# Second attention layer of an eight-core transformer kernel: copies, reciprocal rows and output splits placed on other engines, first projections in another order

## The chip, the cores and the metric

The kernel runs on the 8 cores of one Trainium2 chip, each core with a program of the same shape and its own data. The time is the device time of the slowest core in microseconds (us). Lower is better.

## What is computed

Four residual blocks follow one another, each closed by a layernorm: an attention layer with rotary positions and a 128-token window, a gated feed-forward layer, a second attention layer with ALiBi distances, and a second gated feed-forward layer. The change lies in the second attention layer, whose reference is:

```
qkv = hidden_states @ w_attn + b_attn
q, k, v = jnp.split(qkv, 3, axis=-1)          # 32 heads of width 16
scores = jnp.einsum('bqhd,bkhd->bhqk', q, k) * (1 / 16)
bias = slopes[:, None, None] * rel[None, :, :]
scores = jnp.where(causal, scores + bias, -jnp.inf)
attn = jax.nn.softmax(scores, axis=-1)
out = jnp.einsum('bhqk,bkhd->bqhd', attn, v).reshape(B, S, HIDDEN)
return out @ w_proj + b_proj
```

The input is 4 sequences of 512 tokens of width 512. Two cores share a sequence; in the second half of the kernel each computes keys and values for all 512 tokens and queries, outputs and the last feed-forward layer for its own 256.

## The kernel before

Every float32 product is made of three TensorE products of split operands (high x high, high x low, low x high). A "split" is a copy to the high part and a subtraction that gives the low part. Engines are programmed apart and meet at semaphores only; within an engine the order is written out by hand, so an instruction that waits holds everything behind it.

The 32 heads are handled in 4 chunks of 8 heads (CH = 4). A chunk is 3 quads of 4 units, 12 units in all; 48 units make the layer. A unit fills one PSUM bank of 128x512 scores. In the first quad of a chunk (units 0 to 3 of 12, the "short" ones) a unit is two heads of 256 keys for the first 128 own tokens; in the other two quads (the "long" ones) it is one head of 512 keys for the other 128.

The main loop of every engine goes over 24 duos d of two units, 2d and 2d+1. Per duo:

- TensorE runs `l1_scores(d + 2)` (line 778, 12 matmuls), then `l1_transposes` of both units (line 792, 8 transposes into the two transpose banks T[0] for even and T[1] for odd units), and in every second duo the 32 matmuls of `l1_pv` (line 818). After the third quad of a chunk it also transposes the reciprocals (`l1_recip_transposes`, line 828) into the free half of the output bank.
- VectorE runs `l1_mask` (line 1514: add the distances, scale, negate, row minimum) two duos ahead and copies the odd unit's transposes from T[1] to SBUF (`l1_pT`, line 1524).
- ScalarE runs `l1_exp` (line 1123) one duo ahead and copies the even unit's transposes from T[0] (its `l1_pT`, recorded under the helper's line 978).

A transposition waits for the exponentials of its unit and for the copy that frees its bank, so the copy of unit 2d must be done before the transposes of unit 2d+2.

At the end of a chunk a chain runs across the engines: VectorE inverts the sums (`l1_recip`, line 1531), ScalarE widens them to rows (`l1_recip_rows`), TensorE transposes the rows (line 828), ScalarE copies them out (`l1_recipT`), VectorE multiplies the outputs by them (`l1_normalise`, line 1540), ScalarE and VectorE split the result (`l1_aT_high`, `l1_aT_low`). For chunks 0 to 2 this happens once for all 256 own tokens, in duos 6c+5 to 6c+7; for the last chunk in two halves.

Before the loop TensorE computes values, keys and queries. The second token half of the keys is computed in the order K_ORDER = (2, 3, 0, 1), since keys 2 and 3 lie in banks 0 and 1, which the first scores use; then queries 0 and 1, then `l1_scores(0)`, which waits for the split keys and the split query 0 (`l1_k_high`, `l1_q_high` on ScalarE; `l1_k_low`, line 1496, and `l1_q_low`, line 1502, on VectorE). ScalarE makes query 1's high parts and VectorE its low parts behind those of query 0. Values 2 and 3 and queries 2 and 3 follow among the first scores; query 2 and 3 are split in duos 0 and 1 of the loop.

GpSimd splits the streamed weights (`split`, lines 370 and 372, in pieces of 128x256) and adds bias rows. Its last split in this layer is that of `down1`; after it GpSimd waits until the layer's end.

The output projection `l1_proj(0, chunks)` for the first 128 own tokens takes 3 matmuls per chunk. Chunks 0 to 2 stand after `l1_pv(10)` and ahead of the last two transposes; chunk 3 behind them. Its result goes to `l1_residual(0)` (line 1551) and a layernorm on VectorE, then to `own_transposes(0)` (line 859) at the start of the last feed-forward layer.

Of the kernel before, what the change touches and what calls it, by code (L numbers as in the profile page):

```python
# [15 lines left out]
P = 128  # L16
# [7 lines left out]
H1, D1 = 32, 16  # L24
# [26 lines left out]
def build(nc, x, xT, weights, b12, b12_rows, battn, bias_rows, rope, mask0, rel, ident, headscale, out):  # L51
# [3 lines left out]
    with ctx:  # L55
# [72 lines left out]
        SC = bank[0:4]  # L128
# [109 lines left out]
        K_ORDER = (2, 3, 0, 1)  # L238
# [35 lines left out]
        def heads_of(u):  # L274

            quad, r = divmod(u, 4)
            c, kind = divmod(quad, 3)
            H = c * HPC + 2 * r
            if kind == 0:
                return [(H + e, 0, slice(e * XK, (e + 1) * XK)) for e in range(2)]  # L280
            return [(H + kind - 1, 1, slice(0, YK))]

# [74 lines left out]
        def _(pool):  # L357
# [70 lines left out]
            split("down1")  # L428

# [49 lines left out]
        def _(pe):  # L479
# [283 lines left out]
            def l1_scores(d):  # L763
# [3 lines left out]
                pe.wait_ge(s1_k, 3 if d == 0 else CH)  # L767
# [162 lines left out]
            for c in K_ORDER:  # L930
                l1_keys(c, 1)
            l1_queries(0)
            l1_queries(1)
            l1_scores(0)
# [5 lines left out]
            for d in range(DUOS):  # L940
                if d + 2 < DUOS:
                    l1_scores(d + 2)
                l1_transposes(2 * d)
                l1_transposes(2 * d + 1)
                if d % 2 == 0 and d > 0:
                    n = d // 2 - 1
                    l1_pv(n)
                    if n % 3 == 2:
                        l1_recip_transposes(n // 3, 0)
                    if n == QUADS - 3:  # L950
                        l1_recip_transposes(CH - 1, 0)
                    if n == QUADS - 2:
                        l1_proj(0, range(CH - 1))
            l1_proj(0, (CH - 1,))
# [21 lines left out]
        def _(act):  # L976
# [125 lines left out]
            def l1_k_high(c):  # L1102
                act.wait_ge(s1_kproj, K_ORDER.index(c) + 1)
# [23 lines left out]
            def l1_pT(u):  # L1127
                act.wait_ge(s1_t, u + 1)

                after(act, s1_pv, (u - RING) // 4 + 1)  # L1130
                copy(pT_ring[u % RING], T[0][:, :]).then_inc(s1_pT[0], 1)

            def l1_recip_rows(c, i):

                heads = slice(c * HPC, (c + 1) * HPC)
                which = slice(0, 2) if c < CH - 1 else slice(i, i + 1)
                w = which.stop - which.start
                act.wait_ge(s1_recip, out_no(c, i) + 1)

                after(act, s1_rowsT, out_no(c, i))  # L1140
                copy(recip_rows[:, which], recips1[:, which, heads].unsqueeze(3).to_broadcast([P, w, HPC, D1])) \
                    .then_inc(s1_rows, 1)
# [69 lines left out]
            for c in K_ORDER:  # L1212
                l1_k_high(c)
            l1_q_high(0)
            l1_q_high(1)
            l1_exp(0)
            l1_exp(1)
            for d in range(DUOS):
# [7 lines left out]
                l1_pT(2 * d)  # L1226
                if d < 2:
                    l1_q_high(d + 2)
                if d % 6 == 5 and d < DUOS - 1:
                    l1_recip_rows(d // 6, 0)  # L1230
                if d == DUOS - 5:
                    l1_recip_rows(CH - 1, 0)
                if d == DUOS - 1:
                    l1_recip_rows(CH - 1, 1)
                if d >= 7 and d % 6 == 1:
                    l1_aT_high(d // 6 - 1, 0)
# [16 lines left out]
        def _(dve):  # L1253
# [240 lines left out]
            def l1_k_low(c):  # L1494
                dve.wait_ge(s1_kh, K_ORDER.index(c) + 1)
# [24 lines left out]
            def l1_pT(u):  # L1520
# [3 lines left out]
                nc.vector.tensor_copy(pT_ring[u % RING], T[1][:, :]).then_inc(s1_pT[1], 1)  # L1524
# [109 lines left out]
            for c in K_ORDER:  # L1634
                l1_k_low(c)
            l1_q_low(0)
            l1_q_low(1)
            dve.wait_ge(s_rel, 16)
            l1_mask(0)
            l1_mask(1)  # L1640
            l1_values(2)
# [3 lines left out]
            for d in range(DUOS):  # L1645
# [4 lines left out]
                if 2 * d + 4 < UNITS:  # L1650
                    l1_mask(2 * d + 4)
                l1_pT(2 * d + 1)
# [10 lines left out]
                if d >= 7 and d % 6 == 1:  # L1663
                    l1_aT_low(d // 6 - 1, 0)
# [131 lines left out]
```

## Time and profile before

| | us |
|---|---|
| median of 2 runs | 552.48 (551.98 to 552.99) |
| the profiled execution, its time | 551.96 |
| its span, first to last instruction, core 1 | 550.1 |
| spans of the 8 cores | 543.8 to 550.1 |
| TensorE busy in the span | 505.3 (92%) |
| VectorE / ScalarE / GpSimd busy | 432.1 / 289.7 / 287.1 |
| mean granted TensorE clock, core 1 | 0.985 of full speed |

The profiled execution lies 0.52 us below the median of the runs, and 1.86 us of its time are outside its span. Times inside the span are counted from the first instruction of core 1, the slowest. The second attention layer's first scores begin at 442.19, its first transposes at 453.69 and its last at 515.17; the span ends at 550.1.

### The profile page before, as it was taken

How to read it: one execution, taken by the hardware profiler on the slowest of the kernel's cores; microseconds unless marked ns; L12 is line 12 of the kernel's file. 1: busy time of each engine (PE TensorE's matmuls, PEld its weight loads, DVE VectorE, ACT ScalarE, POOL GpSimd, SP SyncE). 2: the span in 40 equal slices, each digit the busy share in tenths (PEclk: the TensorE clock that was granted, in tenths of full speed). 3: DMA queues.
4: the chain of work that ended last, by engine and by line, in shares of the span. 5: the costliest groups of instructions: out<-in, count | busy, mean ns of one | idle time of the engine just before them, and what ended most of it. 6: DMA issues, size and time to landing. Idle time of an engine off the chain costs nothing.

```text
span 550.1 us, 9799 instructions; the slowest of 8 cores (543.8 to 550.1 us)
## 1 busy us (share of the span) xinstructions
PE 505.3 (92%) x3336; PEld 429.7 (78%) x3336; DVE 432.1 (79%) x1060; ACT 289.7 (53%) x750; POOL 287.1 (52%) x469
## 2 busy tenths in 40 slices
PE   2887699999999999999999999997999999999894
PEld 1676588888888888888888888886997976767672
DVE  2677879888888888888887887868978549877685
ACT  3444744756646655655555556540311349888420
POOL 0478896941960970971850760696865839100010
PEclk9998889999999999999999999998999999999998
DMA  7571313220221212212130130133031313000001
GB/s 153 176 217 54 124 58 97 96 76 23 81 74 39 77 43 74 76 40 76 48 109 0 39 116 1 40 116 96 8 129 55 116 41 109 9 2 2 2 1 39
DMA packets 12722, 37.55 MB, mean 68 GB/s; under 512 B 1792, under 2 KB 1920, under 8 KB 12544
## 3 DMA queue, kind: packets, MB, share of 16 engines
q1 hardware_dynamic: 12672, 36.91, 21.8%
q8 instruction: 27, 0.44, 0.3%
q14 instruction: 23, 0.19, 0.1%
HBM read 36.38 MB, written 0.52 MB: 67 GB/s over the span
## 4 chain that ended last, share of the span: by engine, by line
PE 46%; DVE 34%; ACT 10%; issue 6%; DMA 3%; DVEq 1%; SPq 0%; ACTq 0%
PE bank L437 12%; PE bank L439 11%; PE bank L438 11%; DVE probs L1307 5%; DVE probs L1327 4%; DVE work L1286 3%; PE bank L575 3%; DVE work L1285 3%; ACT work L978 3%; DVE work L1284 3%; PE bank L792 3%; PE bank L778 2%; DVE xn L1360 2%; DVE pT_hl L1263 2%; DMA stage<-in_w_kv 2%
## 5 line engine op out<-in xcount | busy, mean ns | idle before, releaser
L370 POOL CAST wq_h<-stage 128x256 fp32r<-128x256 f32 x88 | 41.4, 470 | 105.0 <-PE bank L439 98.2
L372 POOL TENSOR_TENSOR wo_l<-stage,wo_h 128x256 fp32r<-128x256 f32 x96 | 75.4, 785 | 7.7
L978 ACT ACTIVATE work<-bank 64x512 f32<-64x512 f32 (+3 forms) x109 | 62.7, 578 | 26.1 <-PE bank L439 19.4
L437 PE MATMUL bank<-xT_h,wq_h 128*128 128x512 f32 (+1 forms) x200 | 72.7, 363 | 3.9 <-DVE work L1284 2.6
L372 POOL TENSOR_TENSOR wq_l<-stage,wq_h 128x256 fp32r<-128x256 f32 x88 | 70.5, 801 | 7.1
L438 PE MATMUL bank<-xT_l,wq_h 128*128 128x512 f32 (+1 forms) x200 | 71.5, 357 | 0.0
L439 PE MATMUL bank<-xT_h,wq_l 128*128 128x512 f32 (+1 forms) x200 | 71.2, 356 | 0.0
L1018 ACT ACTIVATE probs<-probs,negmax 128x256 f32<-128x256 f32 (+1 forms) x128 | 60.4, 476 | 11.9 <-DVE negmax L1307 10.7
L437 PE MATMUL bank<-wo_h,aT_h 128*128 128x512 f32 x152 | 61.5, 404 | 1.8 <-DVE aT_l L1263 1.8
L978 ACT ACTIVATE q_hl<-work 128x512 fp32r<-128x512 f32 x32 | 20.3, 633 | 75.7 <-DVE work L1286 75.7
L439 PE MATMUL bank<-wo_h,aT_l 128*128 128x512 f32 x152 | 59.4, 391 | 0.0
L438 PE MATMUL bank<-wo_l,aT_h 128*128 128x512 f32 x152 | 59.3, 390 | 0.0
L1307 DVE CUSTOM_DVE_ANT_0 probs<-bank,tables 128x256 f32<-128x256 f32 (+1 forms) x128 | 44.7, 386 | 12.2 <-DVE negmax L1307 7.2
L370 POOL CAST wo_h<-stage 128x256 fp32r<-128x256 f32 x96 | 43.4, 452 | 12.1 <-PE bank L439 8.4
L437 PEld LDWEIGHTS bank<-xT_h,wq_h 128*128 128x128 f32 x200 | 38.7, 194 | 10.3 <-POOL wo_l L372 2.4
L437 PE MATMUL bank<-xT_h,wkv_h 128*128 128x512 f32 (+1 forms) x96 | 36.7, 383 | 10.5 <-DVE xT_l L1263 10.5
L439 PEld LDWEIGHTS bank<-xT_h,wq_l 128*128 128x128 f32 x200 | 38.6, 193 | 5.6
L438 PEld LDWEIGHTS bank<-xT_l,wq_h 128*128 128x128 f32 x200 | 38.6, 193 | 4.6
L1327 DVE TENSOR_SCALAR probs<-probs,recips 128x128 f32<-128x128 f32 (+1 forms) x96 | 41.0, 489 | 0.8
L437 PE MATMUL bank<-k_hl,q_hl 128*128 128x256 f32 (+1 forms) x128 | 37.6, 294 | 2.5 <-DVEq L1313 1.4
L372 POOL TENSOR_TENSOR wkv_l<-stage,wkv_h 128x256 fp32r<-128x256 f32 x44 | 37.6, 854 | 3.5
L370 POOL CAST wkv_h<-stage 128x256 fp32r<-128x256 f32 x44 | 19.0, 433 | 36.8 <-DMA stage<-in_w_kv 22.5
(157 smaller groups left out, 1419.5 us busy)
## 6 DMA issues: line engine op xcount, KB each, us to landing
stage<-in_w_q SPq DMA_DIRECT2D x16, 512.0 KB, 3.6
stage<-in_w_o SPq DMA_DIRECT2D x16, 512.0 KB, 3.6
stage<-in_w_kv SPq DMA_DIRECT2D x16, 256.0 KB, 2.9
stage<-in_w_down SPq DMA_DIRECT2D x4, 512.0 KB, 3.7
probs<-in_xT SPq DMA_DIRECT2D x4, 256.0 KB, 8.8
xn<-in_x SPq DMA_DIRECT2D x1, 1024.0 KB, 9.4
stage<-in_w_up0a SPq DMA_DIRECT2D x2, 512.0 KB, 3.6
stage<-in_w_up0b SPq DMA_DIRECT2D x2, 512.0 KB, 3.6
```

The costliest lines, as they stand in the source:

```text
L370: nc.gpsimd.tensor_copy(w_h[key][:, piece], raw).then_inc(s_high, 1)
L372: last = nc.gpsimd.tensor_tensor(w_l[key][:, piece], raw, word(w_h[key][:, piece]), ALU.subtract)
L437: nc.tensor.matmul(out_ap, ah, bh, start=first, stop=False, skip_group_check=skip)
L438: nc.tensor.matmul(out_ap, ah, bl, start=False, stop=False, skip_group_check=skip)
L439: return nc.tensor.matmul(out_ap, al, bh, start=False, stop=last, skip_group_check=skip)
L575: last = nc.tensor.transpose(T[b][:, k * P:(k + 1) * P], probs[:, h % 2, i, c0:c0 + P], ident_t[:, :])
L792: last = nc.tensor.transpose(T[u % 2][:, j * P:(j + 1) * P], probs_ring[u % RING][:, j * P:(j + 1) * P], ident_t[:, :])
L978: return nc.scalar.activation(dst, src, ACT.Copy)
L1018: nc.scalar.activation(probs[:, h % 2, i, lo:256], probs[:, h % 2, i, lo:256], ACT.Exp, bias=negmax[:, col:col + 1], scale=-1.0, accum_out ...
L1284: nc.vector.tensor_tensor(rot, src[:, :], cos_t, ALU.mult).then_inc(s_a_free[b], 1)
L1307: nc.vector.tensor_tensor_reduce(out=probs[:, h % 2, i, lo:256], in0=S[i // 2][:, (i % 2) * 256 + lo:(i % 2) * 256 + 256], in1=mask_t[:, i ...
L1327: last = nc.vector.tensor_scalar(pr, pr, recips[:, c0 + i:c0 + i + 1], None, ALU.mult)
```

## The change

1. Copies of short units. ScalarE no longer copies the transposes of unit 12c+2; VectorE does, so that of the four short units of a chunk VectorE copies three (1, 2, 3) and ScalarE one (0). Of the long units each still copies half.
2. For chunks 0 to 2 GpSimd makes the reciprocal rows, the high part of the outputs and the low part. It does so in its queue behind the split of `down1`. ScalarE and VectorE drop these steps; the last chunk stays as it was.
3. The second key halves and the first queries run in the order key 0, key 1, query 0, key 2, key 3, scores 0, query 1. The score banks are renumbered so that the first duo's scores use banks 2 and 3. The first scores wait for two split keys, not three. VectorE splits query 1 behind the first two masks.
4. `l1_proj(0, ...)` for all four chunks stands behind the last two transposes.

```
@@ -125,7 +125,7 @@
 
         bank = [ctx.enter_context(nc.psum_tensor(f"bank{i}", [P, 512], f32)) for i in range(8)]
         A, S, T, O = bank[0:2], bank[2:4], bank[4:6], bank[6:8]
-        SC = bank[0:4]
+        SC = bank[2], bank[3], bank[0], bank[1]
 
         s_ident = sem("identity_loaded")
         s_rope = sem("rotary_and_mask_loaded")
@@ -235,7 +235,6 @@
         FFNS = ((1, 0, (0, 1)), (2, 256, (2, 3)))
 
         V_BANK = (0, 1, 6, 7)
-        K_ORDER = (2, 3, 0, 1)
         K_BANK, Q_BANK1 = (bank[2], bank[3], bank[0], bank[1]), (T[0], T[1], O[0], O[1])
 
         PROJ_BANK = (O[0], bank[0])
@@ -279,6 +278,10 @@
             if kind == 0:
                 return [(H + e, 0, slice(e * XK, (e + 1) * XK)) for e in range(2)]
             return [(H + kind - 1, 1, slice(0, YK))]
+
+        def copies_of(u):
+
+            return u % 2 == 0 and u % 12 != 2
 
         def outs_of(c):
 
@@ -427,6 +430,17 @@
             pool.wait_ge(s1_kproj, CH)
             split("down1")
 
+            for c in range(CH - 1):
+                pool.wait_ge(s1_recip, c + 1)
+
+                after(pool, s1_rowsT, c)
+                nc.gpsimd.tensor_copy(recip_rows, recips1[:, :, c * HPC:(c + 1) * HPC].unsqueeze(3)
+                                      .to_broadcast([P, 2, HPC, D1])).then_inc(s1_rows, 1)
+                pool.wait_ge(s1_out, c + 1)
+                nc.gpsimd.tensor_copy(aT_h[:, c, 0:OWN], out1T).then_inc(s1_aT_h, 1)
+                pool.wait_ge(s1_aT_h, c + 1)
+                nc.gpsimd.tensor_tensor(aT_l[:, c, 0:OWN], out1T, word(aT_h[:, c, 0:OWN]), ALU.subtract).then_inc(s1_aT, 1)
+
             pool.wait_ge(s_bias, 48)
             for i, t in enumerate(OWN_TILES):
                 pool.wait_ge(s2_tr, 2 * i + 2)
@@ -764,7 +778,7 @@
 
                 c = d // 6
 
-                pe.wait_ge(s1_k, 3 if d == 0 else CH)
+                pe.wait_ge(s1_k, 2 if d == 0 else CH)
                 pe.wait_ge(s1_q, 2 * c + 2)
 
                 after(pe, s1_masked, 2 * d - 2)
@@ -927,11 +941,13 @@
             transpose_x(3)
             l1_keys(2, 0)
             l1_keys(3, 0)
-            for c in K_ORDER:
-                l1_keys(c, 1)
+            l1_keys(0, 1)
+            l1_keys(1, 1)
             l1_queries(0)
+            l1_keys(2, 1)
+            l1_keys(3, 1)
+            l1_scores(0)
             l1_queries(1)
-            l1_scores(0)
             l1_values(2)
             l1_scores(1)
             l1_values(3)
@@ -949,9 +965,7 @@
                         l1_recip_transposes(n // 3, 0)
                     if n == QUADS - 3:
                         l1_recip_transposes(CH - 1, 0)
-                    if n == QUADS - 2:
-                        l1_proj(0, range(CH - 1))
-            l1_proj(0, (CH - 1,))
+            l1_proj(0, range(CH))
             l1_pv(QUADS - 1)
             l1_recip_transposes(CH - 1, 1)
             l1_proj(1, range(CH - 1))
@@ -1100,7 +1114,7 @@
                 copy(xn[64:P, t, :], xn[64:P, t + 1, :]).then_inc(s1_own, 1)
 
             def l1_k_high(c):
-                act.wait_ge(s1_kproj, K_ORDER.index(c) + 1)
+                act.wait_ge(s1_kproj, c + 1)
                 nc.scalar.activation(k1_h[:, c, :], K_BANK[c][:, :], ACT.Identity,
                                      bias=battn_t[:, CH + c:CH + c + 1]).then_inc(s1_kh, 1)
 
@@ -1128,18 +1142,15 @@
                 act.wait_ge(s1_t, u + 1)
 
                 after(act, s1_pv, (u - RING) // 4 + 1)
-                copy(pT_ring[u % RING], T[0][:, :]).then_inc(s1_pT[0], 1)
-
-            def l1_recip_rows(c, i):
-
-                heads = slice(c * HPC, (c + 1) * HPC)
-                which = slice(0, 2) if c < CH - 1 else slice(i, i + 1)
-                w = which.stop - which.start
-                act.wait_ge(s1_recip, out_no(c, i) + 1)
-
-                after(act, s1_rowsT, out_no(c, i))
-                copy(recip_rows[:, which], recips1[:, which, heads].unsqueeze(3).to_broadcast([P, w, HPC, D1])) \
-                    .then_inc(s1_rows, 1)
+                copy(pT_ring[u % RING], T[u % 2][:, :]).then_inc(s1_pT[u % 2], 1)
+
+            def l1_recip_rows(i):
+
+                c = CH - 1
+                act.wait_ge(s1_recip, c + i + 1)
+
+                after(act, s1_rowsT, c + i)
+                copy(recip_rows[:, i], recips1[:, i, c * HPC:].unsqueeze(2).to_broadcast([P, HPC, D1])).then_inc(s1_rows, 1)
 
             def l1_recipT(c, i):
 
@@ -1209,9 +1220,11 @@
             gather_own(0)
             transpose_x(3)
             gather_own(1)
-            for c in K_ORDER:
-                l1_k_high(c)
+            l1_k_high(0)
+            l1_k_high(1)
             l1_q_high(0)
+            l1_k_high(2)
+            l1_k_high(3)
             l1_q_high(1)
             l1_exp(0)
             l1_exp(1)
@@ -1223,17 +1236,14 @@
                 if 2 * d + 2 < UNITS:
                     l1_exp(2 * d + 2)
                     l1_exp(2 * d + 3)
-                l1_pT(2 * d)
+                if copies_of(2 * d):
+                    l1_pT(2 * d)
                 if d < 2:
                     l1_q_high(d + 2)
-                if d % 6 == 5 and d < DUOS - 1:
-                    l1_recip_rows(d // 6, 0)
                 if d == DUOS - 5:
-                    l1_recip_rows(CH - 1, 0)
+                    l1_recip_rows(0)
                 if d == DUOS - 1:
-                    l1_recip_rows(CH - 1, 1)
-                if d >= 7 and d % 6 == 1:
-                    l1_aT_high(d // 6 - 1, 0)
+                    l1_recip_rows(1)
                 if d == DUOS - 3:
                     l1_aT_high(CH - 1, 0)
             l1_recipT(CH - 1, 1)
@@ -1492,7 +1502,7 @@
                 nc.vector.tensor_tensor(pairs, halves(bank[V_BANK[t]][:, :]), halves(bv_row), ALU.add).then_inc(s1_v, 1)
 
             def l1_k_low(c):
-                dve.wait_ge(s1_kh, K_ORDER.index(c) + 1)
+                dve.wait_ge(s1_kh, c + 1)
                 nc.vector.scalar_tensor_tensor(k1_l[:, c, :], K_BANK[c][:, :], battn_t[:, CH + c:CH + c + 1],
                                                word(k1_h[:, c, :]), ALU.add, ALU.subtract).then_inc(s1_k, 1)
 
@@ -1521,7 +1531,7 @@
                 dve.wait_ge(s1_t, u + 1)
 
                 after(dve, s1_pv, (u - RING) // 4 + 1)
-                nc.vector.tensor_copy(pT_ring[u % RING], T[1][:, :]).then_inc(s1_pT[1], 1)
+                nc.vector.tensor_copy(pT_ring[u % RING], T[u % 2][:, :]).then_inc(s1_pT[u % 2], 1)
 
             def l1_recip(c, i):
 
@@ -1631,13 +1641,15 @@
             l1_values(0)
             l1_values(1)
             transpose_x(3)
-            for c in K_ORDER:
-                l1_k_low(c)
+            l1_k_low(0)
+            l1_k_low(1)
             l1_q_low(0)
-            l1_q_low(1)
+            l1_k_low(2)
+            l1_k_low(3)
             dve.wait_ge(s_rel, 16)
             l1_mask(0)
             l1_mask(1)
+            l1_q_low(1)
             l1_values(2)
             l1_mask(2)
             l1_mask(3)
@@ -1649,6 +1661,8 @@
                     l1_normalise(CH - 1, 0)
                 if 2 * d + 4 < UNITS:
                     l1_mask(2 * d + 4)
+                if not copies_of(2 * d):
+                    l1_pT(2 * d)
                 l1_pT(2 * d + 1)
                 if 2 * d + 4 < UNITS:
                     l1_mask(2 * d + 5)
@@ -1660,8 +1674,6 @@
                     l1_recip(CH - 1, 0)
                 if d == DUOS - 1:
                     l1_recip(CH - 1, 1)
-                if d >= 7 and d % 6 == 1:
-                    l1_aT_low(d // 6 - 1, 0)
                 if d == DUOS - 3:
                     l1_aT_low(CH - 1, 0)
             l1_residual(0)
```

## Rows read from the trace of the kernel before

**Rows 1.** The page's head: the span and the range over the cores.

```profile
span 550.1 us, 9799 instructions; the slowest of 8 cores (543.8 to 550.1 us)
```

**Rows 2.** Windows: stretch, length, busy time of PE, PEld, DVE, ACT, POOL, clock, DMA.

```profile
442.19:453.69 11.50, 11.50 (x78) 9.38 (x78) 5.13 (x20) 4.46 (x17) 3.25 (x7) 1.00 0.16 48
453.69:468.70 15.01, 13.82 (x163) 10.24 (x161) 13.72 (x39) 13.28 (x36) 13.97 (x27) 1.00 0.33 106
468.70:484.31 15.61, 15.00 (x196) 11.25 (x194) 12.51 (x42) 13.66 (x41) 0.55 (x1) 1.00 0.01 3
484.31:499.95 15.64, 15.01 (x197) 11.25 (x195) 12.53 (x42) 13.67 (x41) 0.00 (x0) 1.00 0.01 2
499.95:510.99 11.04, 9.57 (x119) 6.86 (x118) 8.74 (x28) 9.72 (x31) 0.00 (x0) 1.00 0.01 1
```

**Rows 3.** TensorE in order of time: start, length, [idle before <-releaser]; first scores.

```profile
442.19 0.39 PE L778 MATMUL bank<-k_hl,v_hl 32*128 32x256 f32 x2 [1.15 <-DVE aT_l L1502]
```

**Rows 4.** ScalarE and VectorE in order of time, query 0 and 1 split.

```profile
439.64 0.47 ACT L1111 ACTIVATE tables<-bank,battn_t 128x256 f32<-128x256 f32 x1 [0.75 <-PE bank L439]
...
440.69 0.49 DVE L1502 SCALAR_TENSOR_TENSOR aT_h<-tables,headscale_t,v_hl 128x256 fp32r<-128x256 f32 x1 [1.02 <-ACT v_hl L1115]
441.09 0.95 DVE L1502 SCALAR_TENSOR_TENSOR aT_l<-tables,headscale_t,v_hl 128x256 fp32r<-128x256 f32 x1
```

**Rows 5.** GpSimd in order of time: the last pieces of two weight splits.

```profile
440.85 0.91 POOL L372 TENSOR_TENSOR wo_l<-stage,wo_h 128x256 fp32r<-128x256 f32 x1
...
468.51 0.73 POOL L372 TENSOR_TENSOR wkv_l<-stage,wkv_h 128x256 fp32r<-128x256 f32 x1
```

**Rows 6.** Waits in the loop, 454 to 513: sum, times, longest.

```profile
PE bank L792 <- ACT work L978: 3.8, 9, 0.8
```

**Rows 7.** TensorE in order of time, the turn from chunk 1 to 2.

```profile
486.35 0.44 PE L828 MATMUL bank<-ident_t,tables 128*128 128x128 f32 x2
...
488.11 1.07 PE L792 MATMUL bank<-ident_t,probs 128*128 128x128 f32 x8 [0.43 <-ACT work L978]
...
490.27 1.06 PE L792 MATMUL bank<-ident_t,ring 128*128 128x128 f32 x8 [0.20 <-ACT work L978]
```

**Rows 8.** ScalarE in order of time, the same turn.

```profile
483.16 0.57 ACT L978 ACTIVATE ring<-bank 128x512 f32<-128x512 f32 x1
485.10 0.42 ACT L978 ACTIVATE tables<-recips 128x256 f32<-128x256 f32 x1 [1.37 <-DVE recips L1531]
...
487.39 0.84 ACT L978 ACTIVATE work<-bank 128x512 f32<-128x512 f32 x2
...
490.02 0.41 ACT L978 ACTIVATE aT_h<-work 128x256 fp32r<-128x256 f32 x1
```

**Rows 9.** VectorE in order of time, the same turn.

```profile
484.82 0.25 DVE L1531 RECIPROCAL recips<-sums 128x16 f32<-128x16 f32 x1
...
488.26 0.42 DVE L1540 TENSOR_TENSOR work<-bank,work 128x256 f32<-128x256 f32 x1 [1.43 <-ACT work L978]
```

**Rows 10.** Groups by shape, 468.7 to 500: the copies and the low part.

```profile
L1524 DVE COPY work<-bank 128x512 f32<-128x512 f32 x8 | 5.5, 691 | 0.4 <-PE bank L792 0.4
...
L978 ACT ACTIVATE work<-bank 128x512 f32<-128x512 f32 x8 | 4.6, 581 | 0.2
...
L1263 DVE TENSOR_TENSOR aT_l<-work,aT_h 128x256 fp32r<-128x256 f32 x2 | 0.9, 426 | 0.0
```

**Rows 11.** TensorE in order of time, the third duo's transposes.

```profile
458.32 1.20 PE L792 MATMUL bank<-ident_t,ring 128*128 128x128 f32 x8 [0.73 <-ACT work L978]
```

**Rows 12.** TensorE in order of time, the end of the loop.

```profile
510.99 1.06 PE L792 MATMUL bank<-ident_t,probs 128*128 128x128 f32 x8 [0.84 <-ACT work L978]
...
513.00 0.50 PE L437 MATMUL bank<-wo_h,aT_h 128*128 128x512 f32 x1
...
516.51 0.39 PE L439 MATMUL bank<-wo_h,aT_l 128*128 128x512 f32 x1
```

**Rows 13.** ScalarE in order of time, its copy of unit 44.

```profile
512.36 0.58 ACT L978 ACTIVATE work<-bank 128x512 f32<-128x512 f32 x1
```

More of the change, by code:

```diff
@@ L281, in heads_of, with copies_of @@
             return [(H + kind - 1, 1, slice(0, YK))]
+        def copies_of(u):
+            return u % 2 == 0 and u % 12 != 2
         def outs_of(c):
@@ L428, in _ @@
             split("down1")
+            for c in range(CH - 1):
+                pool.wait_ge(s1_recip, c + 1)
+                after(pool, s1_rowsT, c)
+                nc.gpsimd.tensor_copy(recip_rows, recips1[:, :, c * HPC:(c + 1) * HPC].unsqueeze(3)
+                                      .to_broadcast([P, 2, HPC, D1])).then_inc(s1_rows, 1)
+                pool.wait_ge(s1_out, c + 1)
+                nc.gpsimd.tensor_copy(aT_h[:, c, 0:OWN], out1T).then_inc(s1_aT_h, 1)
+                pool.wait_ge(s1_aT_h, c + 1)
+                nc.gpsimd.tensor_tensor(aT_l[:, c, 0:OWN], out1T, word(aT_h[:, c, 0:OWN]), ALU.subtract).then_inc(s1_aT, 1)
             pool.wait_ge(s_bias, 48)
@@ L929, in _ @@
             l1_keys(3, 0)
-            for c in K_ORDER:
-                l1_keys(c, 1)
+            l1_keys(0, 1)
+            l1_keys(1, 1)
             l1_queries(0)
+            l1_keys(2, 1)
+            l1_keys(3, 1)
+            l1_scores(0)
             l1_queries(1)
-            l1_scores(0)
             l1_values(2)
@@ L1130, in l1_pT, with l1_recip_rows @@
                 after(act, s1_pv, (u - RING) // 4 + 1)
[L1131 to L1142, printed above, removed]
+                copy(pT_ring[u % RING], T[u % 2][:, :]).then_inc(s1_pT[u % 2], 1)
+            def l1_recip_rows(i):
+                c = CH - 1
+                act.wait_ge(s1_recip, c + i + 1)
+                after(act, s1_rowsT, c + i)
+                copy(recip_rows[:, i], recips1[:, i, c * HPC:].unsqueeze(2).to_broadcast([P, HPC, D1])).then_inc(s1_rows, 1)
             def l1_recipT(c, i):
@@ L1211, in _ @@
             gather_own(1)
-            for c in K_ORDER:
-                l1_k_high(c)
+            l1_k_high(0)
+            l1_k_high(1)
             l1_q_high(0)
+            l1_k_high(2)
+            l1_k_high(3)
             l1_q_high(1)
@@ L1633, in _ @@
             transpose_x(3)
-            for c in K_ORDER:
-                l1_k_low(c)
+            l1_k_low(0)
+            l1_k_low(1)
             l1_q_low(0)
-            l1_q_low(1)
+            l1_k_low(2)
+            l1_k_low(3)
             dve.wait_ge(s_rel, 16)
```

31 lines of the change are left out of this document (13 added, 18 removed).

## The prediction

> **What bounds the kernel now.** I read the page's head first [rows 1]: the profiled execution has a span of 550.1 us, its time is 551.96, and the median of the runs is 552.48, so a change inside the span is taken from all three alike. The kernel is one long order, and the edits touch only the stretch from about 434 to 517. So I read, in this order, the windows of that stretch, the waits of TensorE in it, and then the three engines side by side at each place where TensorE stands still.
>
> The windows [rows 2] are cut at TensorE's own events: first scores 442.19, transposes of duo 0 at 453.69, of duo 6 at 468.70, of duo 12 at 484.31, of duo 18 at 499.95, of duo 22 at 510.99. TensorE is busy 11.50 of 11.50, 13.82 of 15.01, 15.00 of 15.61, 15.01 of 15.64 and 9.57 of 11.04. ScalarE is next with 13.67 of 15.64, VectorE has 12.53. So the layer is TensorE's work plus its idle time, and that idle time is all that these edits can win: 1.19 in chunk 0, 0.61 and 0.63 in the two middle chunks, 1.47 in the last, and 1.15 ahead of the first scores [rows 3]. Sum 5.05 us, 0.9% of the span. The waits name the cause in the loop: transposes waiting for ScalarE's copy, 3.8 us in 9 times [rows 6]. The granted clock is 1.00 in these windows.
>
> **First scores.** TensorE waited 1.15 us ahead of 442.19 for VectorE's low part of query 0 [rows 3], so it had finished at 441.04. ScalarE started on query 0 at 439.64, when its bank filled, and VectorE's two low parts ran 440.69 to 442.04 [rows 4]. In the new order query 0 comes third instead of fifth. ScalarE's start had stood idle 0.75 for the projection [rows 4]; a projection takes 441.04 minus 439.6 = 1.44 us. Query 0's bank thus fills two projections earlier, at 439.64 minus 2.88 = 436.76, and its split ends by about 442.04 minus 2.88 = 439.2. Scores 0 stand behind key 3, and that projection ends where query 0's did, at 439.6. So they start at 439.6 without a wait, query 1 follows them, and everything behind is early by the whole 1.15. Keys 0 and 1 are split ahead of query 0 on VectorE, so the lower key count costs nothing. Key 2 and 3 are split while TensorE does scores 0 and query 1; the second duo's scores come some 5 us later.
>
> What can eat into it: the second low part took 0.95 where the first took 0.49, and GpSimd was in a subtraction of 0.91 from 440.85 [rows 4, 5]. Moved forward, both low parts meet GpSimd's split of the projection's weights. The Trainium skill (SBUF — State Buffer, "SBUF: two separate sides") says that a VectorE instruction with two SBUF inputs and a GpSimd instruction share one pair of ports as an exclusive lock, held for the whole instruction; the row fits that, and by it the term would be nearer its lower end. From the rows alone, one more 0.46 (0.95 minus 0.49) moves the end of the split from 439.2 to 439.6, the point where it begins to count. I take 1.1, bounds 0.7 (two further stalls of that size, less the slack) and 1.15.
>
> **The turn between chunks, three times.** The middle one is the pattern. ScalarE ends a copy at about 483.7 and then waits 1.37 us for the inverted sums, which stand on VectorE behind two masks; it makes the rows at 485.10 [rows 8] after the inversion of 484.82 [rows 9]. All its later work is late by that: its two copies start at 487.39, VectorE waits 1.43 for the second of them and normalises only at 488.26 [rows 8, 9]. TensorE pays 0.43 at 488.11 and 0.20 at 490.27, both for ScalarE's copy [rows 7].
>
> GpSimd now makes the rows. ScalarE loses the wait of 1.37 and 0.42 and later 0.41 of work [rows 8]. The exponentials that ran from 485.5 to 487.4 may start at 483.7, but the second of them needs a mask that VectorE ends just ahead of its inversion, so they end near 486.0 and the copy of unit 24 near 486.5. Unit 25's copy is VectorE's as before. The duo at 488.11 then starts at 487.68. TensorE's transposed rows are ready at about 486.8 [rows 7], ScalarE copies them by 487.2, VectorE normalises by 487.6 instead of 488.6. Next VectorE has mask, copy of unit 26 (new), copy of 27, mask: 0.69 a copy [rows 10], a mask no more. Unit 26's transposes are in at about 488.3, so its copy ends near 489.1 and 27's near 489.7. TensorE wants the banks at 487.68 plus (490.27 minus 0.20 minus 488.11) = 489.64 for the even unit and 0.5 later for the odd one. Both are there, with 0.5 us to spare. So both stalls go, 0.63 a turn, three turns: 1.9 us. Bounds 0 and 1.9. What is late next is TensorE itself.
>
> Loads after the edit, for a chunk of 15.0: ScalarE 13.67 less a copy 0.58, rows 0.42, high part 0.41 = 12.3; VectorE 12.53 plus a copy 0.69 less a low part 0.43 = 12.8 [rows 2, 8, 10]. Both stay under TensorE's 15.01.
>
> **GpSimd's part.** It has no rows of a widening copy. Nearest is its 128x256 subtraction, 0.73 to 0.91 [rows 5]; its plain copies of that size are shorter. TensorE asked for the rows at 486.35, the sums were inverted at 485.07: about 1.1 us are free, so I cost it at nothing. The outputs' split (two such instructions, 1.6 us) has most of a chunk until the next normalisation wants its buffer. In chunk 0 it is queued behind the split of down1, which ended at 469.24 [rows 5]. That split starts when values are done, so it comes 1.15 earlier too, at 468.1; rows at 468.7, wanted at about 469.5. Nothing, or 0.6 if chunk 0 runs without a stall. The subtraction on GpSimd is slower than the 0.43 on VectorE, but nobody waits for it. Bounds for all of GpSimd's part: 0 to 0.6 lost (a gain is in the term above).
>
> **Chunk 0.** Its 1.19 idle holds 0.73 at 458.32, a wait for ScalarE's copy of unit 2 [rows 2, 11]. This copy is VectorE's now, but in duo 1, behind the split of query 2 (0.95 to 1.4 us for the two low parts while GpSimd works [rows 4]) and a mask. I get its end at 1.0 to 0.5 us behind TensorE's wish, the same size as the stall that goes. The other stalls may shrink, since ScalarE has one copy less. I take 0, bounds a loss of 0.4 and a gain of 1.1.
>
> **End of the loop.** At 510.99 TensorE has waited 0.84 for ScalarE [rows 12]. ScalarE was behind there by the rows of the second turn and its other steps; without them I expect the copy of unit 42 some 0.35 earlier (0 to 0.84). The moved projection: before, transposes 1.0, outputs 1.0, nine matmuls to 515.17, the last transposes, three matmuls to 516.90 [rows 12]. Now the last transposes come first. Their cover is gone: they need ScalarE's copy of unit 44, ended at 512.94 [rows 13], against TensorE ready at 513.00 [rows 12]. So no wait, or 0.1 for a semaphore, and up to 0.4 if ScalarE doesn't move with TensorE. The twelve matmuls end at the same 516.9, since only the order inside TensorE's work changes, and it is their end that the residual and the layernorm wait for. The last outputs lose a wait of 0.2 that nobody needs. Term 0, bounds a loss of 0.4 and a gain of 0.2.
>
> **Sum.** 1.1 + 1.9 + 0 + 0 + 0.35 + 0 = 3.35 us, call it 3.4. The profiled 551.96 becomes 548.6, the median 552.48 becomes 549.1.
>
> **Rivals.**
> - *VectorE's queue holds the bank* (20%). VectorE's third copy stands behind a normalisation that waits for ScalarE, which waits for TensorE's transposed rows. If that hand-over takes 0.5 us more than I read, TensorE waits in duo 8 (14, 20) for VectorE instead of ScalarE and most of the 1.9 stays: 1.1 + 0.4 = 1.5 us, 551.0. For it speaks the wait of 1.43 in the same place, against it that the wait came from ScalarE's lateness.
> - *Everything clears* (13%). Chunk 0 and the whole 0.84 go too: 1.15 + 1.9 + 1.1 + 0.84 = 5.0 us, 547.5.
> - *The first scores still wait* (7%), as the two engines' lock lasts longer than a stall: 1.9 + 0.35, so 550.2.
> - *GpSimd's widening is slow* (8%, slower). TensorE's queue stops at the row transposes in every turn. Free are 1.1 us; each us beyond costs 1 us of TensorE three times. The 3.4 are used up at 1.1 + 1.13 = 2.2 us, three times the nearest row. At 3.3 us an instruction the loss is 6.6, net +3.2: 555.7. Against it is only that row, and its shape is another.
> - The forecast itself: 52%, 547.9 to 550.3 from its bounds.
>
> **Range and chances.** Forecast, all clear, and the two weak gains hold 92%; 547.3 to 551.2 holds about 85% of these with the spread of the runs (1.0 between two). A measurement of this kernel tells 2%, or 11 us, from no change; the idle time of the stretch is 5.05, so no case gets faster by that. A slower by 11 us needs GpSimd at 1.1 + (11 + 3.4) / 3, almost 6 us. Faster 0.01, same 0.97, slower 0.02.
>
> **What would show it.** The wait ahead of the first scores under 0.2; TensorE busy over 15.0 of 15.1 from duo 6 to 12 and 12 to 18; no transposes waiting for ScalarE's copy in duos 7 and 8; ScalarE with no wait for the inverted sums except in the last chunk; the end of the 12 projection matmuls about 5.9 after duo 22's transposes. Wrong would be: row transposes that wait for GpSimd, or transposes of duos 2, 8, 14, 20 that wait for VectorE's copy.

## The result, and the profile after

| | before | changed |
|---|---|---|
| median of the runs, us | 553.17 (41 runs) | 551.75 (42 runs) |
| profiled execution, us | 551.96 | 549.1 |
| its span, slowest core | 550.1 | 547.3 |

The ratio of the changed kernel to the one before is 0.9972, 95% interval 0.9961 to 0.9983. That is 1.55 us less (0.94 to 2.16). I had forecast 3.35 us less and a time of 549.1 in 547.3 to 551.2; the measured 551.75 lies above it. The ratio is made without the runs in which the cores of a die ran at a lower granted clock, so it isn't the quotient of the medians.

The cores reach the second attention layer at times that differ by up to 8 us within one execution, so I compare what follows: the *stage*, from the transposes ahead of the last key halves to the end of the span. Spans are printed to 0.1 us, so a stage is good to 0.05. It begins with these rows, of core 1 before and of core 4, the slowest, of the changed kernel.

```profile
428.22 1.10 PE L494 MATMUL bank<-ident_t,xn 128*128 128x128 f32 x8 [0.27 <-DVE xn L1454]
```

```profile
427.92 1.10 PE L508 MATMUL bank<-ident_t,xn 128*128 128x128 f32 x8 [0.31 <-DVE xn L1464]
```

Over the eight cores of the profiled execution the stage has a median of 121.90 us before (121.76 to 122.19) and 119.37 in the changed kernel (119.30 to 119.51): 2.53 us less, and the two ranges lie far apart. On the two slowest cores the parts are, with the duos cut at the transposes' starts:

| | before | changed | difference |
|---|---|---|---|
| stage start to duo 0 | 25.47 | 24.22 | -1.25 |
| duo 0 to 6 (chunk 0) | 15.01 | 15.68 | +0.67 |
| duo 6 to 12 | 15.61 | 14.92 | -0.69 |
| duo 12 to 18 | 15.64 | 14.92 | -0.72 |
| duo 18 to 22 | 11.04 | 10.59 | -0.45 |
| duo 22 to the end | 39.11 | 39.05 | -0.06 |

The windows of the changed kernel answer to [rows 2], with the same columns:

```profile
440.00:452.14 12.14, 12.14 (x82) 10.04 (x79) 5.86 (x21) 5.45 (x20) 4.73 (x10) 1.00 0.14 45
452.14:467.82 15.68, 14.04 (x162) 10.23 (x160) 14.39 (x40) 13.65 (x38) 14.50 (x27) 1.00 0.31 101
467.82:482.74 14.92, 14.92 (x196) 11.24 (x195) 12.82 (x42) 12.83 (x39) 1.53 (x3) 1.00 0.01 3
482.74:497.66 14.92, 14.92 (x196) 11.24 (x195) 12.84 (x42) 12.88 (x39) 1.52 (x3) 1.00 0.01 2
497.66:508.25 10.59, 9.53 (x119) 6.86 (x118) 9.18 (x28) 8.16 (x26) 1.52 (x3) 1.00 0.01 2
```

In the middle chunks TensorE is busy 14.92 of 14.92: nothing is left to win there but its own work. In chunk 0 it now stands still 1.64 us instead of 1.19. TensorE's rows at the places that the prediction spoke of, in order of time:

```profile
439.22 0.39 PE L792 MATMUL bank<-k_hl,v_hl 32*128 32x256 f32 x2
...
457.33 1.23 PE L806 MATMUL bank<-ident_t,ring 128*128 128x128 f32 x8 [1.29 <-DVE work L1534]
...
484.77 0.44 PE L842 MATMUL bank<-ident_t,tables 128*128 128x128 f32 x2
...
508.25 1.06 PE L806 MATMUL bank<-ident_t,probs 128*128 128x128 f32 x8 [0.98 <-ACT work L992]
...
510.34 1.06 PE L806 MATMUL bank<-ident_t,ring 128*128 128x128 f32 x8
...
513.77 0.39 PE L453 MATMUL bank<-wo_h,aT_l 128*128 128x512 f32 x1
```

The first scores have no wait (before 1.15, [rows 3]). The row transposes of the turn have none for GpSimd, and no transposes of duos 13 and 14 wait ([rows 7] had 0.43 and 0.20). But duo 2 waits 1.29 for VectorE's copy, where it waited 0.73 for ScalarE's [rows 11], and duo 22 waits 0.98 for ScalarE's (0.84 in [rows 12]). The last transposes stand at 510.34, 2.09 after duo 22, and the projection ends at 514.16, 5.91 after it: exactly as before (516.90 less 510.99). The first own tokens' layernorm, which waits for that end, doesn't see the move.

### The profile page after: what moved, and what is told of

It reads as the page before. It is cut to its first block, busy times and chain, and to the rows that moved or that the text cites. A ratio compares the mean times of both kernels' runs of the same rounds, so it can differ in the third digit from the quotient of the medians.

```text
span 547.3 us, 9799 instructions; the slowest of 8 cores (542.3 to 547.3 us)
## 1 busy us (share of the span) xinstructions
PE 505.5 (92%) x3336; PEld 430.5 (79%) x3336; DVE 432.2 (79%) x1061; ACT 286.7 (52%) x740; POOL 293.1 (54%) x478
## 4 chain that ended last, share of the span: by engine, by line
PE 50%; DVE 34%; ACT 7%; issue 6%; DMA 3%; DVEq 1%; SPq 0%; ACTq 0%
PE bank L451 12%; PE bank L453 12%; PE bank L452 12%; DVE probs L1317 5%; DVE probs L1337 4%; PE bank L806 4%; DVE work L1296 3%; PE bank L792 3%; PE bank L589 3%; DVE work L1294 3%; DVE work L1295 3%; ACT work L992 2%; DVE xn L1370 2%; PE bank L832 2%; DVE pT_hl L1273 2%
## 5 line engine op out<-in xcount | busy, mean ns | idle before, releaser
L992 ACT ACTIVATE work<-bank 64x512 f32<-64x512 f32 (+3 forms) x105 | 60.8, 579 | 28.2 <-PE bank L453 19.1
```

The source lines that it names most:

```text
L992: return nc.scalar.activation(dst, src, ACT.Copy)
```

## Experiments

Each kernel was run beside the one before on the same chip. "Stage" is the median over the eight cores of its profiled execution; the lengths between duos are those of its slowest core.

**Each edit alone.** The order of first keys and queries, from the kernel before:

```
-        SC = bank[0:4]
+        SC = bank[2], bank[3], bank[0], bank[1]
...
-            for c in K_ORDER:
-                l1_keys(c, 1)
-            l1_queries(0)
-            l1_queries(1)
-            l1_scores(0)
+            l1_keys(0, 1)
+            l1_keys(1, 1)
+            l1_queries(0)
+            l1_keys(2, 1)
+            l1_keys(3, 1)
+            l1_scores(0)
+            l1_queries(1)
```

> Stage length here and below: from the four-block transposes ahead of the last key halves (428.22 in the kernel before, core 1) to the end of the span; 121.9 us on every core of the kernel before, 119.4 on every core of the changed one. Theory (the four edits add up, each place by itself): the new order of keys and queries alone takes the wait ahead of the first scores away, stage 120.7 (1.2 less), turns between chunks still 15.6. Rival (what is won ahead of the loop is paid back in chunk 0, where the chain over query 2 and 3 sets the time): stage 121.5 or more, duo 0 to duo 6 over 15.6.

Stage 120.62, 1.28 less; ratio 0.9987 (0.9974 to 1.0000). Chunk 0 stays at 15.00 and the turns at 15.64 and 15.63. The gain ahead of the loop is kept whole; the rival falls.

GpSimd's part alone:

```
             split("down1")
+            for c in range(CH - 1):
+                (rows, high part and low part of chunk c)
...
-                if d % 6 == 5 and d < DUOS - 1:
-                    l1_recip_rows(d // 6, 0)
```

> Only the rows and the output splits of chunks 0 to 2 on GpSimd. Theory (ScalarE's wait for the inverted sums is the whole cause of the turn's stalls, the copy's move is not needed): duo 6 to 12 and 12 to 18 take 14.9 to 15.0, chunk 0 stays at 15.0, stage 120.0 (1.9 less). Rival (the third copy on VectorE is needed for the turn): the turns stay above 15.3, stage 121.2 or more.

Stage 119.62, 2.28 less; ratio 0.9964 (0.9941 to 0.9988). Duo 6 to 12 and 12 to 18 take 14.92 each, chunk 0 14.98, and duo 18 to 22 takes 10.27 instead of 11.04. Taking the rows and the output splits from ScalarE and VectorE clears the turns, and the copies needn't move for it. The run takes away ScalarE's wait for the inverted sums together with 0.83 us of ScalarE's work and 0.43 of VectorE's. The next one bears on which of them counts: there ScalarE loses a copy of 0.58 in the turn, keeps the wait, and the turns stay at 15.57.

The copies alone:

```
+        def copies_of(u):
+            return u % 2 == 0 and u % 12 != 2
...
-                l1_pT(2 * d)                 # ScalarE
+                if copies_of(2 * d):
+                    l1_pT(2 * d)
...
+                if not copies_of(2 * d):     # VectorE
+                    l1_pT(2 * d)
```

> Only the copy of units 2, 14, 26, 38 by VectorE. Theory (the copy of unit 2 on VectorE, behind the split of query 2, costs chunk 0 its 0.67, and in the turns it helps little as the wait for the inverted sums stays): duo 0 to 6 takes 15.5 to 15.8, the turns 15.4 to 15.6, stage 121.9 to 122.6, so no gain or a loss. Rival (the copy is what relieves the turns): turns 15.1 or less, stage under 121.3.

Longer: ratio 1.0044 (1.0023 to 1.0065), stage 123.09, 1.19 more, which is beyond what I had written. Chunk 0 takes 15.68, the turns 15.57 and 15.58, and duo 18 to 22 takes 11.64 instead of 11.04, a place where I had expected nothing. Two cores take over 16.4 in chunk 0 and one loses 1.6 behind duo 22; "Stage against whole" comes back to them. VectorE and TensorE in duos 0 to 2 of this kernel, in order of time:

```profile
457.64 0.62 DVE L1507 SCALAR_TENSOR_TENSOR aT_h<-tables,headscale_t,v_hl 128x256 fp32r<-128x256 f32 x1
458.18 0.95 DVE L1507 SCALAR_TENSOR_TENSOR aT_l<-tables,headscale_t,v_hl 128x256 fp32r<-128x256 f32 x1
459.06 0.68 DVE L1519 CUSTOM_DVE_ANT_0 probs<-bank,rel_t 128x512 f32<-128x512 f32 x1
...
459.66 1.28 DVE L1529 COPY work<-bank 128x512 f32<-128x512 f32 x2
```

```profile
460.49 1.22 PE L796 MATMUL bank<-ident_t,ring 128*128 128x128 f32 x8 [1.29 <-DVE work L1529]
```

VectorE splits query 2 (0.62 and 0.95), makes a mask (0.68) and only then, at 459.66, the copies of units 2 and 3; TensorE waits 1.29 for the first, where it waited 0.73 for ScalarE's [rows 11].

The projection alone:

```
-                    if n == QUADS - 2:
-                        l1_proj(0, range(CH - 1))
-            l1_proj(0, (CH - 1,))
+            l1_proj(0, range(CH))
```

> Only the projection of all four chunks behind the last two transposes. Theory (it changes the order inside TensorE's work and nothing that the residual waits for): stage 121.9, within 0.15; duo 22 to 23 takes 2.1 instead of 4.2. Rival (the last transposes now wait for ScalarE's copy without cover): stage 122.3 or more.

Stage 121.84, 0.06 less; ratio 1.0014 (0.9997 to 1.0031). Duo 22 to 23 takes 2.09. It is worth nothing.

The four differences add up to -1.28 - 2.28 + 1.19 - 0.06 = -2.43, against -2.53 for all together: the edits act each by itself.

**The changed kernel without the moved copies.**

```
-            return u % 2 == 0 and u % 12 != 2
+            return u % 2 == 0
```

> The changed kernel with all even units copied by ScalarE again. Theory (the copies' move is only a loss): chunk 0 back to about 15.0 from 15.68, turns 14.9, stage 118.7 (0.7 less than the changed kernel). Rival (without it ScalarE is late in the turns again): chunk 0 15.0 but turns 15.2 or more, stage 119.4 or more.

Stage 118.39, ratio 0.9943 (0.9922 to 0.9964). Chunk 0 takes 14.98, the middle chunks 14.92, duo 18 to 22 10.28. So in the changed kernel the copies cost 0.98: 0.70 in chunk 0, as expected, and 0.31 in the last duos, which I hadn't foreseen. TensorE's row of duo 2 is that of before again:

```profile
458.47 1.18 PE L806 MATMUL bank<-ident_t,ring 128*128 128x128 f32 x8 [0.73 <-ACT work L992]
```

**Only unit 2 back to ScalarE.**

```
-            return u % 2 == 0 and u % 12 != 2
+            return u % 2 == 0 and (u % 12 != 2 or u == 2)
```

> The changed kernel, only the copy of unit 2 (chunk 0) by ScalarE again; units 14, 26 and 38 stay with VectorE. Theory (the loss of the copies sits in two places: 0.7 in chunk 0, where VectorE's copy stands behind the split of query 2, and 0.3 in the last chunk): duo 0 to 6 takes 15.0, 6 to 18 as before at 29.8, 18 to 22 stays at 10.6, stage 118.7. Rival (the later duos pay for chunk 0's shorter time, since all engines are tied to TensorE's pace): stage 119.2 or more.

One execution, so there is no ratio. Stage 118.71. Chunk 0 14.98, duo 6 to 12 and 12 to 18 14.92, duo 18 to 22 still 10.59. The two losses are apart, and the copies of units 14 and 26 cost nothing. The last one lies behind unit 38: ScalarE's row of the last chunk's reciprocals, first of the kernel before, then of the changed one:

```profile
506.29 0.31 ACT L978 ACTIVATE tables<-recips 128x128 f32<-128x128 f32 x1 [0.53 <-DVE recips L1531]
```

```profile
503.86 0.31 ACT L992 ACTIVATE tables<-recips 128x128 f32<-128x128 f32 x1 [1.90 <-DVE recips L1541]
```

The inversion (503.63 in the changed kernel) stands on VectorE behind the masks and copies of duo 19. It comes 2.67 after that duo's transposes (500.96); in the kernel without the moved copies it comes 2.34 after them (504.30 and 501.96) and ScalarE waits 1.09. The extra copy makes it 0.33 later, which is the 0.31 lost. ScalarE stands there with all its later work behind it, and duo 22 waits.

**What else holds chunk 0.** From the kernel without the moved copies, queries 2 and 3 still leave their banks in duos 0 and 1, but are split later:

```
-                if d < 2:
-                    l1_q_high(d + 2)
+                if d < 2:
+                    l1_q_raw(d + 2)
+                if d in (5, 9):
+                    l1_q_high(2 if d == 5 else 3)     # VectorE's low parts in the same duos
```

> The changed kernel without the moved copies, and the split of queries 2 and 3 in duos 5 and 9 instead of 0 and 1 (their banks are still emptied in duos 0 and 1). Theory (chunk 0's 1.2 to 1.5 us of stall come from these splits, which hold VectorE and ScalarE in duos 0 and 1): duo 0 to 6 takes 13.5 to 13.9; then GpSimd, which ends the last weight split some 15.5 after duo 0's transposes, is late with chunk 0's rows by about 0.5, so duo 6 to 12 takes 15.3 to 15.5; stage 117.4 to 118.0 against 118.44 without the late split. Rival (the stalls are a start-up of the pipeline of engines and come in any order): duo 0 to 6 stays at 14.7 or more and the stage at 118.3 or more.

Stage 117.65, ratio 0.9930 (0.9907 to 0.9952). Chunk 0 takes 13.58, TensorE without a gap in it. Duo 6 to 12 takes 15.83 on the slowest core and 15.57 to 15.69 on the others, more than I expected. On the slowest core TensorE waits 0.67 at the row transposes for GpSimd, whose queue has just ended the weight split. TensorE's row, then GpSimd's:

```profile
470.21 0.44 PE L843 MATMUL bank<-ident_t,tables 128*128 128x128 f32 x2 [0.67 <-POOL tables L438]
```

```profile
469.03 0.79 POOL L376 TENSOR_TENSOR wkv_l<-stage,wkv_h 128x256 fp32r<-128x256 f32 x1
469.76 0.39 POOL L438 COPY tables<-recips 128x256 f32<-128x256 f32 x1
```

On six of the eight cores TensorE waits 0.42 to 0.44, and there GpSimd's queue isn't the cause: GpSimd has ended its weights and stands idle 0.51 until VectorE has inverted the sums. VectorE and then GpSimd on core 0:

```profile
465.39 0.48 DVE L1519 SCALAR_TENSOR_TENSOR aT_h<-tables,headscale_t,v_hl 128x256 fp32r<-128x256 f32 x1
465.78 0.95 DVE L1519 SCALAR_TENSOR_TENSOR aT_l<-tables,headscale_t,v_hl 128x256 fp32r<-128x256 f32 x1
466.66 0.24 DVE L1548 RECIPROCAL recips<-sums 128x16 f32<-128x16 f32 x1
```

```profile
465.60 0.85 POOL L376 TENSOR_TENSOR wkv_l<-stage,wkv_h 128x256 fp32r<-128x256 f32 x1
466.97 0.40 POOL L438 COPY tables<-recips 128x256 f32<-128x256 f32 x1 [0.51 <-DVE recips L1548]
```

The inversion stands behind the split of query 2, which is now in duo 5 and runs beside GpSimd's last weight piece: its second low part takes 0.95. A further 0.17 is lost in duo 11 to 12 (2.08 for 1.91), behind the split of query 3.

**The last chunk's rows on GpSimd too.** ScalarE's `l1_recip_rows` of the first half goes, GpSimd makes it behind chunk 2's outputs:

```
-                if d == DUOS - 5:
-                    l1_recip_rows(0)
...
+            pool.wait_ge(s1_recip, CH)
+            pool.wait_ge(s1_rowsT, CH - 1)
+            (GpSimd: rows of the last chunk, first half)
```

> As the one before, and the rows of the last chunk's first half by GpSimd as well, so that ScalarE doesn't wait 1.9 for the inverted sums at 503.9. Theory (that wait sets the end of the loop): duo 18 to 22 takes 9.8 to 10.0 instead of 10.28, stage 0.3 to 0.5 under the kernel before it. Rival (TensorE's own work sets these duos without the moved copies): 10.2 or more, stage within 0.1 of it.

Duo 18 to 22 takes 9.92 instead of 10.27, as expected, but duo 22 to 23 takes 2.38 instead of 2.09, as TensorE waits 0.30 there for ScalarE's copy of unit 44: most of it is given back, and the stage is 117.56, only 0.09 less where I had expected 0.3 to 0.5. Ratio 0.9926 (0.9902 to 0.9950).

**Chunk 0's rows ahead of the weight split.** In GpSimd's queue, from the last kernel:

```
+            (rows of chunk 0)
             pool.wait_ge(s1_kproj, CH)
             split("down1")
-            (rows, outputs of chunk 0)
+            (outputs of chunk 0)
             (rows, outputs of chunks 1 and 2)
```

> As the late split with the last rows on GpSimd, but GpSimd makes chunk 0's rows ahead of its last weight split and splits chunk 0's outputs behind it. Theory (the 0.7 to 0.9 in duo 6 are GpSimd's queue alone): duo 6 to 12 takes 14.9 again, duo 0 to 6 stays at 13.6, stage 116.9, time about 5 us under the kernel before, ratio 0.991. Rival (the weight split, moved behind, delays chunk 1's rows or the last layer): duo 12 to 18 over 15.2 or the stage 117.5 or more.

The wait in duo 6 is gone, duo 6 to 7 takes 3.32. That doesn't prove the theory of the queue: GpSimd now stands idle while VectorE splits query 2, whose low parts take 0.48 each, so the queue and the meeting of the two engines went together, and on six cores of the kernel before the queue was free already. The stage is 117.77 and duo 6 to 12 takes 15.78 (15.58 on two cores), since a new 0.84 stands in duo 11 to 12 (2.75 for 1.91). Ratio 0.9933 (0.9909 to 0.9958). The stage is what the rival gave, but not for its reason, as chunk 1's rows aren't late. VectorE splits query 3 in duo 9, and its low parts take 1.02 and 0.61 beside GpSimd's last weight piece and the high part of chunk 0's outputs (first fence VectorE, second GpSimd). The masks behind them are late, ScalarE's exponentials wait for these, and TensorE for ScalarE's copy (third fence).

```profile
478.56 1.02 DVE L1529 SCALAR_TENSOR_TENSOR aT_h<-tables,headscale_t,v_hl 128x256 fp32r<-128x256 f32 x1
479.50 0.61 DVE L1529 SCALAR_TENSOR_TENSOR aT_l<-tables,headscale_t,v_hl 128x256 fp32r<-128x256 f32 x1
```

```profile
478.56 0.73 POOL L376 TENSOR_TENSOR wkv_l<-stage,wkv_h 128x256 fp32r<-128x256 f32 x1
479.23 0.60 POOL L440 CAST aT_h<-work 128x256 fp32r<-128x256 f32 x1
```

```profile
483.83 1.06 PE L819 MATMUL bank<-ident_t,probs 128*128 128x128 f32 x8 [0.63 <-ACT ring L1005]
```

**Query 3 split in duo 14.** Only the duo is changed, from 9 to 14.

> As the rows first, with query 3 split in duo 14 instead of 9, when GpSimd is done with its weights. Theory (the 0.8 that appeared in duo 11 are VectorE's low parts of query 3, made longer by GpSimd's split beside them): duo 6 to 12 takes 14.9, 12 to 18 stays at 14.9 to 15.1, stage 116.8 to 117.0. Rival (any further work on VectorE and ScalarE in a full chunk costs about as much wherever it stands): the sum of 6 to 18 stays at 30.5 or more, stage 117.5 or more.

Stage 116.95, ratio 0.9907 (0.9879 to 0.9936): the fastest kernel here, 4.95 us less in the stage and about 5.1 in the whole. Its windows from duo 0 on, columns as in [rows 2]:

```profile
454.12:467.70 13.58, 13.58 (x163) 10.22 (x161) 11.38 (x35) 12.24 (x34) 5.42 (x11) 1.00 0.26 78
467.70:482.66 14.96, 14.96 (x197) 11.25 (x195) 13.06 (x43) 13.89 (x43) 10.07 (x19) 1.00 0.14 38
482.66:497.58 14.92, 14.92 (x197) 11.24 (x195) 13.16 (x43) 13.98 (x42) 1.53 (x3) 1.00 0.01 2
497.58:507.50 9.92, 9.49 (x119) 6.86 (x118) 8.24 (x26) 8.56 (x26) 1.82 (x4) 1.00 0.01 2
```

TensorE is busy throughout chunks 0 to 2. The rival falls. The kernels with query 3 split late tell apart where its work stands, 1 us of VectorE's and 0.9 of ScalarE's: in duo 9 beside GpSimd it costs 0.84, in duo 14 nothing. In duo 9 with GpSimd idle, as in the first kernel with late splits, the low parts take 0.48 and 0.47 and the loss is 0.17:

```profile
478.67 0.48 DVE L1519 SCALAR_TENSOR_TENSOR aT_h<-tables,headscale_t,v_hl 128x256 fp32r<-128x256 f32 x1
479.07 0.47 DVE L1519 SCALAR_TENSOR_TENSOR aT_l<-tables,headscale_t,v_hl 128x256 fp32r<-128x256 f32 x1
```

So of the 0.84 the meeting with GpSimd is 0.67, and 0.17 is the place itself.

**Stage against whole.** The runs show 1.55 where the stage shows 2.53. I ran both kernels again.

> The kernel before once more, as a kernel of its own. The stage lengths say 2.56 us for the change, the runs of the whole kernel 1.55 (0.94 to 2.16). Theory (the rest is the spread of the unchanged part ahead of the stage, whose length differs by up to 8 us between cores of one run): ratio within 0.002 of 1, stage 121.9. Rival (every kernel compared with the one before reads some 0.6 us long in this comparison): ratio 1.001 or more with an interval above 1.

Ratio 0.9999 (0.9977 to 1.0022), stage 121.87. It gives no sign that a kernel reads long in this comparison, but its interval of 1.2 us either way doesn't rule out 0.6.

> The changed kernel once more. Stage 119.4 by both theories. If the rest is spread: ratio nearer to 1 - 2.56/553 = 0.9954 than to 0.9972, or an interval that holds both. If the part ahead of the stage is really longer in the changed kernel: 0.9972 again, with an interval that leaves 0.9954 out.

Ratio 0.9967 (0.9943 to 0.9992), stage 119.45. The interval holds 0.9972 and 0.9954 (1 less 2.53 over 553.17), so it decides nothing. But the runs of this ratio also give the spans of all cores. The mean span of the eight cores fell from 548.57 to 546.32, 2.25 less (1.8 to 2.7), which agrees with the stage; the slowest core's fell from 551.35 to 549.81, 1.54 less (0.4 to 2.6). So on a typical core the gain arrives, and the slowest core is where it is missing, as far as these intervals tell.

Two cores of the profiled execution have stages of 120.19 and 120.21. For the window 445 to 470 the row of the first of them, and below it that of core 0, whose stage is 119.46:

```profile
445.00:470.00 25.00, 23.73 (x250) 18.29 (x248) 18.98 (x54) 18.24 (x53) 19.03 (x35) 0.93 0.20 64
```

```profile
445.00:470.00 25.00, 23.35 (x249) 17.66 (x249) 18.78 (x57) 18.68 (x56) 18.30 (x34) 1.00 0.21 64
```

The granted clock is 0.93 in one and 1.00 in the other. On the first of them it drops for one stretch to 0.50, the lower level of 1.2 GHz, as duo 2's transposes begin, which had waited 1.27 for VectorE's copy and take 1.93 instead of 1.23:

```profile
454.29 1.93 PE L806 MATMUL bank<-ident_t,ring 128*128 128x128 f32 x8 [1.27 <-DVE work L1534]
```

```profile
454.31:457.72 3.41, 3.41 (x40) 2.87 (x40) 3.41 (x8) 2.55 (x7) 3.17 (x7) 0.50 0.37 121
```

Over all the profiles this goes with the moved copy of unit 2. In the three executions of kernels that have it (the changed one twice, the copies alone once) 4 of 24 cores drop to 0.50 within 0.8 us of the start of duo 2's transposes, and chunk 0 then takes 16.44 to 16.60, 0.8 to 0.9 more. In the eleven executions without it, where TensorE waits there 0.73 or not at all, none of 88 cores drops in chunk 0. One more core of the copies alone drops in the same way behind a wait of 0.99 at duo 22 and loses 1.6 there. The longer wait thus seems to bring now and then a lower clock as well, which no median over the cores shows. It can't be all of the missing 1 us: the drops are on one core in six, and the new order alone, whose profile has none, shows the same gap (mean span 1.52 less, slowest core 0.87). The rest stays open.

## Why the prediction was wrong

- *First scores.* Forecast 1.1 with 1.15 as the most, measured 1.25 in the changed kernel and 1.28 alone. The step is right: query 0's split ends by 438.65 and scores 0 start at 439.22 without a wait. Where the 0.1 above the bound comes from I haven't found.
- *The turn.* Forecast 0.63 each, bound 1.9 for three; the middle chunks gave 0.69 and 0.72 and the third 0.74, which is above the bound. Right in cause: without GpSimd the turns stay at 15.6, with it alone they are at 14.92. What is late next is TensorE itself, as written. In its third place the turn was cleared too: duo 18 to 20 takes 5.21 instead of 5.95.
- *GpSimd.* Forecast nothing, and it cost nothing: its row for the widening copy is 0.40, and 1.1 us were free. The slow rival fell. The forecast added 0.6 for chunk 0's rows if chunk 0 ran without a stall. With chunk 0 cleared TensorE waited there 0.42 to 0.67, but on most cores for VectorE's inversion and not for GpSimd's queue.
- *Chunk 0: the step that failed.* The prediction set 0 with bounds of a loss of 0.4 and a gain of 1.1; it measured a loss of 0.67, outside them. The cost of VectorE's copy of unit 2 was too small: I had put it "1.0 to 0.5 us behind TensorE's wish"; it was 1.29, with the two low parts ahead of it taking 1.41, the top of what I had allowed. And the path was wrong: I had let ScalarE's lighter load shrink "the other stalls". ScalarE didn't gain from it, for the masks that its exponentials need stand on VectorE behind the same copy and the split of query 3. In the changed kernel it waits 1.3 us for masks in chunk 0, before 0.3. One of these waits, 0.61 at 460.33, is that of unit 7; its transposes start when the exponential ends, and duo 3 to 4 grows from 2.34 to 2.59 (row below).

```profile
460.33 0.72 ACT L1137 ACTIVATE probs<-probs,negmax 128x512 f32<-128x512 f32 x1 [0.61 <-DVE negmax L1524]
```

- *End of the loop: the second.* Forecast 0.35 on top of the third turn's 0.63, together 0.98; measured 0.45. Without the copy of unit 38 on VectorE it is 0.76. The step "ScalarE was behind there by the rows of the second turn" left out that the last chunk's rows stayed on ScalarE, and that VectorE's third copy delays by 0.33 the sums for which they wait.
- *The projection.* Forecast 0, measured 0.06 alone; the same 5.91 us to its end.
- *The rivals.* "VectorE's queue holds the bank" had the mechanism and not the places. It named duos 8, 14 and 20, where nothing was lost; it happened in duo 2, where VectorE also splits a query, and in the last chunk through the sums. It had 20%. The list of signs of being wrong did name duo 2. "Everything clears" (5.0 us) didn't come with this change, and did with the copies left alone and the query splits moved: 4.95 in the stage.
- *The rest of the miss.* The stage's terms give 2.5 where I summed 3.35, the whole kernel 1.55. And the forecast was set against a median of two runs, 552.48, which 41 runs put at 553.17; 0.69 of the distance between 551.75 and 549.1 is that, more than the 0.55 by which 551.75 lies above the range. The range was also narrower than its terms: their worst bounds add up to a loss of 0.7 us, not to a time of 550.3.

The edits' worth is thus two gains of 1.3 and 2.3 us from which the moved copies took 1.0.

## What to carry to other kernels

Total busy time per chunk said that VectorE had room for a third copy (12.8 of 15.0), and in a full chunk it had. The loss came where the engine had one more job in the same duo: work moved to another engine must be placed in that engine's queue duo by duo, with the irregular duos (first, last) worked out apart, not bounded from the regular one. And when one stall is cleared, look in the same queues for who waits next: here the query splits held 1.4 us, then two meetings of a query split with GpSimd's weights 0.4 to 0.7 each, and each could be moved to a place where nobody waits.

## What the runs showed of the hardware

VectorE's low part of a query, 128x256, takes 0.48 us when GpSimd is idle (442.91 and 443.31 in the changed kernel) and up to 1.02 with GpSimd at its splits beside it (not each time: 0.48 at 465.39 above); a copy or mask of VectorE beside the same work took its usual 0.68. The row with two SBUF inputs is the one that grows. The Trainium skill (SBUF — State Buffer, "SBUF: two separate sides") describes an exclusive lock on a shared pair of ports between such an instruction and a GpSimd instruction that reads SBUF; the trace agrees. At the first scores, where I had weighed it, two low parts took 0.61 each and nobody waited:

```profile
437.50 0.61 DVE L1512 SCALAR_TENSOR_TENSOR aT_h<-tables,headscale_t,v_hl 128x256 fp32r<-128x256 f32 x1 [1.01 <-ACT v_hl L1129]
438.04 0.61 DVE L1512 SCALAR_TENSOR_TENSOR aT_l<-tables,headscale_t,v_hl 128x256 fp32r<-128x256 f32 x1
```

A widening copy of 128x256 from 16 numbers a row took GpSimd 0.40, as much as its plain copy.
